# x normalised by ScalarE in place of VectorE in step 1 of each row, with the transposes of x in slots 8, 9, 11 and 13

## The diff under test

In step 1 the normalising of the next row's x moves from VectorE, (x - mean) * rstd, to ScalarE, rstd * x + (-mean * rstd), in the same slots 5 to 8. GpSimd makes the two small factors. The transposes of the four tiles of x stand in slots 8, 9, 11 and 13 in place of 8, 9, 10 and 11, so that the fourth tile takes its work bank after the transposed maxima of slot 12. The first row's x, ahead of the steps, is normalised by VectorE as before.

```diff
--- before.py
+++ after.py
@@ -166,6 +166,8 @@
         mv = sb("mv", [P, TT, 2])
         var_eps = sb("var_eps", [P, TT])
         rstd = sb("rstd", [P, TT])
+        minus_mean = sb("minus_mean", [P, TT])
+        minus_ratio = sb("minus_ratio", [P, TT])
         minus_half = sb("minus_half", [P, TT])
 
         max_bank = [bank(f"max_bank{i}") for i in range(2)]
@@ -190,6 +192,7 @@
         mb_step, mb_stored = sem("mb_step"), sem("mb_stored")
         x_in, ln_stats, var_done = sem("x_in"), sem("ln_stats"), sem("var_done")
         rstd_done, xhat_done = sem("rstd_done"), sem("xhat_done")
+        mean_negated, ratio_done = sem("mean_negated"), sem("ratio_done")
         work_full, work_read = sem("work_full"), sem("work_read")
         hi_done = sem("hi_done")
         stack_in = [sem(f"stack_in{g}") for g in range(NG)]
@@ -212,11 +215,13 @@
             if g == 0:
                 u += ["v2"]
             if g == 1 and not last:
-                u += [f"x{tt}" for tt in range(TT)]
+                u += [f"x{tt}" for tt in range(TT - 1)]
             if g == NG - 1 and not last:
                 u += ["v0"]
             if not last or g < NG - 1:
                 u += ["m"]
+            if g == 1 and not last:
+                u += [f"x{TT - 1}"]
             if g == 0:
                 u += ["v3"]
             if g == NG - 1 and not last:
@@ -229,7 +234,7 @@
 
 
         QUARTERS = {"q": (0, 1, 2, 3), "k": (4, 5, 6, 7), "v": (8, 9, 10, 10), "v'": (13, 14, 15, 15)}
-        X_TURNS = (8, 9, 10, 11)
+        X_TURNS = (8, 9, 11, 13)
         MAX_TURN = 12
 
         def maxima(k):
@@ -432,10 +437,14 @@
 
                 pool.wait_ge(ln_stats, 2 * (b + 1))
                 pool.tensor_tensor(var_eps[:, :], mv[:, :, 1], var_eps[:, :], ALU.add).then_inc(var_done, 1)
+                pool.tensor_scalar(minus_mean[:, :], mv[:, :, 0], -1.0, None, ALU.mult).then_inc(mean_negated, 1)
                 if not (type(b) is int and b == 0):
                     pool.wait_ge(xhat_done, TT * b)
                 pool.wait_ge(var_done, b + 1)
                 pool.tensor_tensor(rstd[:, :], var_eps[:, :], minus_half[:, :], ALU.pow).then_inc(rstd_done, 1)
+                pool.wait_ge(rstd_done, b + 1)
+                pool.wait_ge(mean_negated, b + 1)
+                pool.tensor_tensor(minus_ratio[:, :], minus_mean[:, :], rstd[:, :], ALU.mult).then_inc(ratio_done, 1)
 
             def step(b, g, first=False, last=False):
                 s = step_of(b, g)
@@ -706,6 +715,12 @@
 
         @block.scalar
         def _(act):
+            def normalise_x(b, tt):
+
+                act.wait_ge(ratio_done, b + 1)
+                act.activation(x_sb[:, tt, :], x_sb[:, tt, :], ACT.Identity, scale=rstd[:, tt:tt + 1],
+                               bias=minus_ratio[:, tt:tt + 1]).then_inc(xhat_done, 1)
+
             def high_of_x(tt, number, count):
                 act.wait_ge(work_full, number + 1)
                 act.activation(xT_hi[:, :, tt * P:(tt + 1) * P],
@@ -807,6 +822,8 @@
                             static, number = use(b, g, what, last)
                             high_of(what, (g + 2) % NG, number, static)
                             stack_high(what, (g + 2) % NG, high_count(b, g, "qk".index(what)))
+                    if g == 1 and not last and 5 <= k < 5 + TT:
+                        normalise_x(b + 1, k - 5)
                     if g == 1 and not last and k in X_TURNS:
                         tt = X_TURNS.index(k)
                         static, number = use(b, 1, f"x{tt}")
@@ -1010,8 +1027,6 @@
                     for i, what in enumerate("qk"):
                         if k == QUARTERS[what][-1] + 1 and (not last or g < NG - 2):
                             low_of(what, (g + 2) % NG, use(b, g, what, last)[0], high_count(b, g, i))
-                    if g == 1 and not last and 5 <= k < 5 + TT:
-                        normalise_x(b + 1, [k - 5])
                     if g == 1 and not last and k - 1 in X_TURNS:
                         tt = X_TURNS.index(k - 1)
                         low_of_x(tt, use(b, 1, f"x{tt}")[0], high_count(b, 1, 2 + tt))
```

## The computation

```python
def layer_norm(x, w, b):
    m = jnp.mean(x, axis=-1, keepdims=True)
    v = jnp.var(x, axis=-1, keepdims=True)
    return (x - m) / jnp.sqrt(v + LN_EPS) * w + b
...
xn = layer_norm(x, norm_w, norm_b)
q = (xn @ q_w + q_b).reshape(Bx, Tx, H, -1)
k = (xn @ k_w + k_b).reshape(Bx, Tx, H, -1)
att = softmax(einsum('bnhl,bmhl->bnmh', q, k) + mask, axis=2)
v = ((xn @ v_w + v_b) * src_mask[:, :, None]).reshape(Bx, Tx, H, -1)
y = jnp.einsum('bnmh,bmhl->bnhl', att, v)
```

## Baseline

| | before |
|---|---|
| median of 3 runs (lowest to highest) | 2807.4 us (2806.84 to 2807.41) |
| profiled execution, its own time | 2812.55 us |
| its span | 2810.7 us |
| mean granted TensorE clock | 0.983 |
| TensorE (PE) matmuls busy | 2677.0 us, 95% |
| VectorE (DVE) busy | 1829.2 us, 65% |
| ScalarE (ACT) busy | 1223.1 us, 44% |
| GpSimd (POOL) busy | 1344.7 us, 48% |
| ACT waiting before the exponentials (L743), by PE exp_bank L519 | 463.9 us |
| DVE waiting before the maxima (L877), by PE max_bank L504 | 318.4 us |

### Profiler output for the unedited kernel

The page is one execution under the profiler, slowest core; times in us unless marked ns, Lnnn a source line. Parts: engine busy times, 40 slices in busy tenths (PEclk is TensorE's granted clock), DMA queues, the critical chain, the costliest instruction groups (busy, mean ns, idle before and its releaser), DMA issues. The chain is left out here.

```text
span 2810.7 us, 43888 instructions
## 1 busy us (share of the span) xinstructions
PE 2677.0 (95%) x13890; PEld 1947.2 (69%) x13890; DVE 1829.2 (65%) x3276; ACT 1223.1 (44%) x2040; POOL 1344.7 (48%) x598
## 2 busy tenths in 40 slices
PE   5899999999999999999999689999999999999997
PEld 3566666666656666666664478888888888888886
DVE  4666666666666665666664666676777767766673
ACT  2355555555555555555555323333333333333332
POOL 0266656666656666665666234334333333343332
PEclk9999999999999999999998799999999999999999
DMA  7556656665666566656653411111111111111100
GB/s 182 125 97 96 95 80 95 100 99 78 99 99 100 78 99 98 97 80 96 96 80 58 147 35 50 49 49 49 49 46 48 47 40 41 42 49 47 36 30 31
DMA packets 114915, 211.44 MB, mean 75 GB/s; under 512 B 12408, under 2 KB 14508, under 8 KB 114876
## 3 DMA queue, kind: packets, MB, share of 16 engines
q1 hardware_dynamic: 78012, 143.81, 22.1%
q10 hardware_dynamic: 36864, 67.13, 18.0%
HBM read 74.87 MB, written 34.18 MB: 39 GB/s over the span
## 5 line engine op out<-in xcount | busy, mean ns | idle before, releaser
L877 DVE TENSOR_REDUCE negmax<-max_bank 128x1 f32<-128x512 f32 x1024 | 681.5, 687 | 320.0 <-PE max_bank L504 318.4
L743 ACT ACTIVATE probs<-exp_bank 128x512 f32<-128x512 f32 x1024 | 586.9, 597 | 520.0 <-PE exp_bank L519 463.9
L282 POOL TENSOR_TENSOR probs_sum<-probs_sum,probs 128x2048 f32<-128x2048 f32 x126 | 581.0, 4611 | 73.6 <-ACT probs L743 69.3
L282 POOL TENSOR_TENSOR probs_sum<-probs 128x2048 f32<-128x2048 f32 x63 | 288.4, 4578 | 572.8 <-ACT probs L743 572.8
L519 PE MATMUL exp_bank<-q_stack,k_stack 100*128 100x512 f32 x1024 | 433.7, 433 | 23.7 <-ACT probs L743 23.1
L504 PE MATMUL max_bank<-k_stack,q_stack 98*128 98x512 f32 x1024 | 423.5, 418 | 23.7 <-DVE negmax L877 18.8
L519 PEld LDWEIGHTS exp_bank<-q_stack,k_stack 100*128 100x128 f32 x1024 | 194.2, 190 | 168.1 <-ACT probs L743 89.3
L504 PEld LDWEIGHTS max_bank<-k_stack,q_stack 98*128 98x128 f32 x1024 | 193.2, 190 | 144.5 <-issue 58.8
L1498 POOL TENSOR_TENSOR sT_lo<-silu,sT_hi 128x512 fp32r<-128x512 f32 x128 | 173.2, 1374 | 174.6 <-DVE sT_hi L1613 174.6
L530 PE MATMUL y_bank<-probs,v_sb 128*32 128x512 f32 x2048 | 249.9, 606 | 0.0
L1279 PE MATMUL b_work<-ident,area 128*128 128x128 f32 x1536 | 192.8, 280 | 27.7 <-DVE area L1582 14.1
(11 more groups left out here) (203 smaller groups left out, 5284.1 us busy)
## 6 DMA issues: line engine op xcount, KB each, us to landing
q_stack<-q_stage ACTq DMA_DIRECT2D x128, 256.0 KB
k_stack<-k_stage ACTq DMA_DIRECT2D x128, 256.0 KB
x_sb<-in_x SPq DMA_DIRECT2D x16, 1024.0 KB, 5.6
q_stack<-q_stage SPq DMA_DIRECT2D x64, 256.0 KB
k_stack<-k_stage SPq DMA_DIRECT2D x64, 256.0 KB
yT_scratch<-y_stage SPq DMA_DIRECT2D x64, 256.0 KB
area<-yT_scratch SPq DMA_DIRECT2D x16, 1024.0 KB, 5.0
area<-in_x SPq DMA_DIRECT2D x64, 256.0 KB, 2.8
```

What stands on the lines that cost most here:

```text
L282: eng.tensor_tensor(probs_sum[:, :, :], so_far, probs[:, mt, :, :], ALU.add).then_inc(probs_added, 1)
L743: act.activation(probs[:, mt, j, :], exp_bank[k % 2][:, :], ACT.Exp).then_inc(exp_done, 1)
L877: dve.tensor_reduce(negmax[:, m:m + 1], max_bank[m % 2][:, :], AXX, ALU.max, negate=True).then_inc(max_done, 1)
```

## Measured

New time over old: 0.9964, so close to no change.

The change makes the kernel 0.36% faster: 2798.73 us (12 runs, 2792.24 to 2805.01) against 2808.0 us (12 runs, 2806.4 to 2810.84), a ratio of 0.9964 with a 95% interval of 0.9956 to 0.9973. The executions after the change scatter over 12.8 us, those before over 4.4 us, and the scatter follows the mean granted TensorE clock that goes with each: 2792.24 to 2793.94 us at 0.981 to 0.982, 2797.47 to 2800.8 us at 0.979, 2802.48 to 2805.01 us at 0.977.

A forecast was written before the change was run, and what follows sets the result against it. Step 1 was taken as bound by slot 10's wait for VectorE and ScalarE at its end. About 1 us earlier value products, half lost in the tail, gave 15 x 0.43 = 6.5 us: 2801 us, 2791 to 2808 (8 in 10).

The forecast's parts named there:

- the wait for the first low half in slot 10: Slot 10 of step 1: third x tile's transposes wait 0.8 us for VectorE's low half of the first; predicted to go away.
- ScalarE's backlog at its end: End of step 1: the step waits for ScalarE, which has five exponentials left after the last high copy of x.
- VectorE loses 2.8 us of work: Step 1: VectorE loses 2.8 us of normalising per step, one tile of it at double length.
- ScalarE then becomes the limit: Step 1 up to slot 11: ScalarE's 10.4 us of work sets when value products start, about 1 us before the old 779.56.
- the last of its seven exponentials: ScalarE, step 1: seven exponentials (4.2 us) from 768.13; the one the value products need ends near 778.5.
- The price of a normalising pass on ScalarE: Step 1: nearest row, masking of v, has 0.72 us duration, successors start after about 0.63; four passes add 2.6 us.
- the tail takes back half: End of step 1: half of the about 1 us is lost to six copies and exponentials of 0.5 to 0.6 us.
- The way to a slower kernel that was named: ScalarE's chain stretches, value products start no earlier, tail's added high copy costs 0.5 us a step: 2815 us; slower: 0.10.
- its first condition: In the slower case, ScalarE's normalising passes take 0.72 us; a wait of about 0.1 us between dependent operations is the other condition.

## Review

### Why the time was forecast rightly, and the sum wasn't

The main cause: step 1 became 1.32 us shorter (23.46 to 22.14 us), which over 15 rows is 19.8 us, and part of that was lost again because TensorE's emptier tail of step 1 makes the granted clock drop at the start of some steps 2, at 1.5 us each: 2 and 4 of them in two traced executions. The medians fell by 9.3 us; that drops make up all of the 10.5 us between isn't shown, since the longer executions were not traced. The forecast of 2801 us (0.43 us a step) came near the measured 2798.7 us by luck: a gain a third of the true size was set against no loss at all.

**That step 1 is bound by the wait for the first low half in slot 10 and by ScalarE's backlog at its end** was right, but incomplete. VectorE also bound the slots 5 to 8: the normalising passes stood between the maxima, and TensorE's weight loads for the next maxima waited 1.4 us a step for VectorE, 0.3 us after the change. The forecast saw that VectorE loses 2.8 us of work and gave it no price. With normalising moved alone, step 1 went from 23.46 to 22.68 us: 0.78 us a step, the larger half of the gain. It shows already at the first transposes, 10.95 us into the step in place of 11.73.

**That ScalarE then becomes the limit, with the products of probabilities and v in slot 11 waiting for the last of its seven exponentials**, was wrong, and it is the step that failed. Forecast was that this exponential ends 17.5 us into the step and that the products start about 1 us earlier than before; they started 2.2 us earlier, at 16.37 us. Only their second half needs that exponential; the first half needs the step's first four, which were done 9.4 us into the step. The second half's weights were loaded at 16.96 us, after waiting 0.44 us for ScalarE, so that the chain was over some 0.6 us before the forecast. Even that wait cost nothing: the products of both halves took 1.92 us, as before. The code says so, with a wait for 4 x (tile + 1) exponentials in front of each half; the forecast read it as one wait for all eight.

**The price of a normalising pass on ScalarE** was put at 0.72 us of duration after the masking of v; it is 0.81 us, with the next operation starting 0.71 us after its start in place of 0.63. The Trainium skill, page "ScalarE: Activation LUTs", section "What ACT_TABLE_LOAD costs", gives 186 ns + 0.833 ns an element with about 93 ns for each pointer operand: an estimate of 706 ns for the masking pass (one pointer) and 799 ns for this one (scale and bias). The trace is within 3% of that, with 723 and 812 ns. The 0.3 us more for four passes don't show in the step: behind the products of slot 11 ScalarE stands idle for 1.52 us, waiting for the third transposes.

**That the tail takes back half** was right: 2.2 us were won up to the products of slot 11 and 0.9 us given back, since the fourth transpose waits 0.84 us for VectorE's low half and the next step 0.71 us for ScalarE. With the transposes moved alone, step 1 fell by 0.54 us.

**What the forecast didn't have is the clock.** Those two waits leave TensorE idle for 1.55 us of the last 3.90 us of step 1, against 0.78 of 3.02 before. With the transposes moved alone, 6 of 15 steps 2 began with a drop (3.4 us at 1.2 GHz, behind the end of step 1) and took 21.8 in place of 20.3 us; the 8 us gained in the steps 1 were gone, with 2811.9 against 2807.6 us and an interval of the ratio that includes 1. With the whole change two traces show 2 and 4 such drops. With four score matmuls of the tail issued twice, in the time in which TensorE waited, step 1 stayed at 22.13 us, TensorE was idle for 0.62 us of the tail, no drop was left, and the kernel took 2789.85 us. That is 5.5 us less than the change in the same series (2795.31), 8.9 less than in its first twelve runs, and 17.8 less than the kernel before (2807.61), near the 19.8 us of the steps 1. The Trainium skill, page "TensorE: Matmul & The Clock Gate", section "What's actually happening", says that the clock is set by how busy TensorE has recently been. The traces agree: drops at the start of a step 2 stood only behind the emptier tails, 12 of 45 in three traces, and none of 15 when these were filled.

**The way to a slower kernel that was named**, a stretched ScalarE chain with 2815 us, didn't come about; its first condition did (passes longer than 0.72 us), but the chain doesn't hold the products of slot 11.

What stays open: why the drops follow only some steps 1 of the same timing, and why with ScalarE's normalising alone the median fell by 6.1 us only, where the rows of the two traces lie 11.9 us apart. The traced execution of the kernel before is 4.9 us longer than the median of its series, and the short ones were not traced.

### What to carry to other kernels

Look up, for each consumer, which part of a producer's output it waits for, before a chain of operations is summed up to it: half of the products of probabilities and v needed four exponentials, not eight. When work leaves an engine that is not the busiest, price the small waits that it caused between its other operations too (here 0.78 us of 1.32). And when a change moves TensorE's idle time to one place, look at the granted clock behind that place: a shorter step can lose again all that it wins, and matmuls that repeat what is there already, put into time that is idle anyway, can win it back.

### What was not expected of the hardware

The granted clock fell to 1.2 GHz for 3.4 us behind some steps 1 whose last 3.9 us held waits of TensorE of 0.84 and 0.71 us, and no longer one; behind the steps 1 of the kernel before, with 0.78 us idle in their last 3.0 us, it never fell. A drop cost 1.5 us of a step of 20.3 us. The mean granted clock of an execution after the change, 0.977 to 0.982, told its time to within some 3 us.
